# One GpSimd power instruction for the inverse root of the head norms

### Which function is being tuned?

```python
def _norm(x):
    return jnp.sqrt(jnp.sum(x * x, axis=-1, keepdims=True)).clip(EPS)
def logmap0(x):
    n = _norm(x)
    return jnp.arctanh(jnp.clip(n, EPS, MAX_TANH_ARG)) * x / n
def expmap0(v):
    n = _norm(v)
    return jnp.tanh(n) * v / n
def plin(x, w, b):
    return expmap0(logmap0(x) @ w + b)
def _to_heads(p):
    B, S, _ = p.shape
    t = logmap0(p).reshape(B, S, H, HD) * (BETA_H / BETA_N)
    return expmap0(jnp.transpose(t, (0, 2, 1, 3)))
...
q = _to_heads(plin(xm, w_q, b_q))
k = _to_heads(plin(xm, w_k, b_k))
v = _to_heads(plin(xm, w_v, b_v))
qt, kt, vt = (logmap0(q), logmap0(k), logmap0(v))
scores = jnp.einsum('bhqd,bhkd->bhqk', qt, kt) / math.sqrt(HD)
attn = jax.nn.softmax(scores, axis=-1)
```

### What does the change do?

One instruction on GpSimd raises the 170 clamped sums to the power -0.5. VectorE signals with `norm2_s` that they are there, and waits for `factor_s`. The exponent is a column that GpSimd fills at the start. GpSimd's wait for `zero_s` stands now for all six of its fills, ahead of the power.

```diff
+        minus_half = sb("minus_half", [P, 1])
...
+            pool_v.memset(minus_half[:, :], -0.5).then_inc(q["zero_s"], 1)
...
-            pool.wait_ge(q["zero_s"], 3)
+            pool.wait_ge(q["norm2_s"], 1)
+            pool.wait_ge(q["zero_s"], 6)
+            pool_v.tensor_tensor(factor[:, :], norm2[:, :], minus_half[:, :].to_broadcast([P, n_heads + n_all]), ALU.pow).then_inc(q["factor_s"], 1)
             pool.wait_ge(q["head_s"], 1)
...
             link(v.tensor_reduce(norm2[:, n_heads:], norm2[:, 0:n_heads].rearrange("p (i h) -> p i h", h=H), AXX, ALU.add))
-            ts(norm2[:, :], norm2[:, :], EPS * EPS, ALU.max)
-            rsqrt(factor[:, :], norm2[:, :])
+            v.tensor_scalar(norm2[:, :], norm2[:, :], EPS * EPS, None, ALU.max).then_inc(q["norm2_s"], 1)
+            dve.wait_ge(q["factor_s"], 1)
             ts(factor[:, n_heads:], factor[:, n_heads:], RATIO * MAX_ARTANH, ALU.mult, RATIO, ALU.min)
```

More of the change, by code:

```diff
@@ L191, in adaln_ffn_kernel @@
         names = """x_in_s ada_in eye_in pre_in post_in local_in layer_in_0 layer_in_1 out_s eyes zero_s
-        cond_rep_s ada_mm ada_s dve_step ln_num ln_den xn_s xT_mm hT_s hsq_s hn_mm cut_s ucut_s u_pool qkv_mm u_s usq_s head_s v_s kq_f_s high_s split_s late_split_s
+        cond_rep_s ada_mm ada_s dve_step ln_num ln_den xn_s xT_mm hT_s hsq_s hn_mm cut_s norm2_s factor_s ucut_s u_pool qkv_mm u_s usq_s head_s v_s kq_f_s high_s split_s late_split_s
         qT_mm kT_mm qT_act qT_dve kT_act kT_dve scores_mm probs_s pv_mm oraw_s oturn_mm otok_s oT_mm oT_s wo_mm asq_s gated_s tanh_in tanh_s a_s
```

### Where does the old version spend its time?

How to read it: one execution, slowest core, us unless ns; L and a number is a source line. 1 busy time by engine, 2 the same in 40 slices (tenths; PEclk the granted TensorE clock), 3 DMA queues, 4 the chain that set the end, 5 groups by cost and what they waited for, 6 DMA issues and landing times.

```text
span 158.2 us, 2669 instructions; the slowest of 8 cores (155.2 to 158.2 us)
## 1 busy us (share of the span) xinstructions
PE 132.4 (84%) x937; PEld 77.3 (49%) x937; DVE 109.4 (69%) x436; ACT 73.2 (46%) x201; POOL 33.4 (21%) x38
## 2 busy tenths in 40 slices
PE   0198799999997899799989909999899964999984
PEld 0134443533344343286434307968584422888573
DVE  0886999912224898748839996576865999466883
ACT  3012454699981311043138903376145991365440
POOL 8200214930000000000019752000003974000000
PEclk9999999999999999999999985799999996599999
DMA  6799980000000000000000000000000000000001
GB/s 107 208 293 343 321 306 30 4 0 0 4 2 0 4 2 0 0 0 0 0 0 4 0 2 0 0 4 0 0 0 4 2 0 0 0 0 4 2 0 33
DMA packets 1837, 6.64 MB, mean 42 GB/s; under 512 B 160, under 2 KB 1056, under 8 KB 1568
## 3 DMA queue, kind: packets, MB, share of 16 engines
q1 hardware_dynamic: 1824, 6.48, 13.7%
HBM read 6.35 MB, written 0.13 MB: 41 GB/s over the span
## 4 chain that ended last, share of the span: by engine, by line
PE 52%; DVE 36%; issue 4%; DMA 4%; ACT 2%; POOL 1%; SPq 0%; DVEq 0%; ACTq 0%
PE bank L392 6%; DVE room L1160 5%; PE bank L500 5%; PE bank L520 4%; PE bank L574 4%; DMA pack_ada<-in_ada 4%; PE bank L313 4%; PE bank L379 3%; PE bank L527 3%; PE bank L553 2%; PE bank L537 2%; PE bank L580 2%; DVE root L1179 2%; PE bank L510 2%; DVE norm_sq L1174 2%
## 5 line engine op out<-in xcount | busy, mean ns | idle before, releaser
L313 PE MATMUL bank<-eye_h 128*128 128x512 f16 x197 | 46.2, 385 | 1.8 <-DVE room L958 1.0
L313 PEld LDWEIGHTS bank<-eye_h 128*128 128x128 f16 x197 | 19.2, 100 | 26.3 <-issue 3.7
L291 POOL TENSOR_TENSOR room<-room,rope_l 128x512 f32<-128x512 f32 x8 | 11.9, 1510 | 75.1 <-ACT room L709 75.1
L685 ACT ACTIVATE room<-bank 128x1024 f32<-128x1024 f32 (+1 forms) x20 | 15.8, 865 | 1.4 <-PE bank L379 1.4
L500 PE MATMUL bank<-pack_eye,room 128*128 128x128 f32 x32 | 7.8, 423 | 8.1 <-DVE room L1196 8.1
L500 PEld LDWEIGHTS bank<-pack_eye,room 128*128 128x128 f32 x32 | 6.6, 225 | 10.0 <-DVE room L1196 9.1
L392 PE MATMUL bank<-room,v_aug 128*32 128x256 f32 (+1 forms) x160 | 10.9, 348 | 0.0
L1160 DVE TENSOR_TENSOR room<-room,rope_l 128x512 f32<-128x512 f32 x8 | 9.4, 1173 | 0.0
L740 ACT ACTIVATE p_loc<-bank,less_max 128x128 f32<-128x128 f32 x24 | 6.4, 398 | 4.8 <-DVE less_max L1201 4.8
L1018 DVE COPY o_raw<-bank 128x256 f32<-128x256 f32 (+1 forms) x5 | 1.9, 372 | 8.9 <-PE bank L392 8.8
L299 POOL TENSOR_TENSOR room<-room 128x512 f32<-128x512 f32 x4 | 6.8, 1724 | 1.7 <-DVE room L1160 1.7
(11 more groups left out here) (248 smaller groups left out, 275.8 us busy)
## 6 DMA issues: line engine op xcount, KB each, us to landing
pack_layer<-in_layer SPq DMA_DIRECT2D x1, 1625.0 KB, 17.5
pack<-in_layer SPq DMA_DIRECT2D x1, 1625.0 KB, 21.3
pack_local<-in_local SPq DMA_DIRECT2D x1, 896.0 KB, 12.4
pack_post<-in_post SPq DMA_DIRECT2D x1, 706.0 KB, 9.9
pack_pre<-in_pre SPq DMA_DIRECT2D x1, 640.0 KB, 7.4
pack_ada<-in_ada SPq DMA_DIRECT2D x1, 387.5 KB, 5.9
x_in<-in_x SPq DMA_DIRECT2D x1, 256.0 KB, 3.1
out<-x_layer SPq DMA_DIRECT2D x2, 64.0 KB, 1.6
```

The source lines that it names most:

```text
L291: pool_v.tensor_tensor(qk_cross[:, t, part].rearrange("p (h a d) -> p h a d", h=LH, a=2), raw[:, :, ::-1, :], rope_l[:, l, 2 + k, t, :].re ...
L313: mm(bk(spare), eye_h[:, :], eye_h[:, :].unsqueeze(1).to_broadcast([P, 4, P]), start=True, stop=True)
L685: ac(probs[:, n % 3, :, 0:width], bank[:, 2 * (n % 2):2 * (n % 2) + 2, 0:width], ACT.Exp, scale=2.0 ** (-2 * EXP_SCALE_BITS) / math.sqrt(H ...
```

### How long did it take before?

| | us |
|---|---|
| median of 3 runs (lowest to highest) | 159.94 (159.85 to 160.23) |
| profiled execution: span of its slowest core, core 2 | 158.2 |
| spans of all cores | 155.2 to 158.2 |
| VectorE busy | 109.4 (69%) |
| TensorE busy, fillers included | 132.4 (84%) |
| ScalarE busy | 73.2 (46%) |
| GpSimd busy | 33.4 (21%), 38 instructions |

### What happened to the run time?

Slower: a run takes 16.4% more time than it did.

| | before | after |
|---|---|---|
| median, us (lowest to highest) | 160.08 (159.85 to 160.55), 4 runs | 186.58 (186.16 to 186.90), 4 runs |
| ratio after to before, 95% interval | | 1.1637 (1.1600 to 1.1675) |
| span of core 2 in the profiled execution | 158.2 | 184.9 |
| GpSimd busy | 33.4 | 60.8 |
| mean granted clock of TensorE on core 2 | 0.957 | 0.889 |

The changed kernel is 16% slower, by 26.5 us. (The ratio and its interval use only the executions in the faster of the chip's two states, and need not equal the ratio of the medians.) The changed instruction answers for nearly all of it, and what follows from its length for the rest. First VectorE's timeline of the kernel after, from the clamp on, which answers to the earlier trace rows; the columns are start, length (both us), engine, line, operation, output and input, and in the bracket the idle time before it with what ended it.

The account below looks back on a forecast made before the run. VectorE was taken to bound the kernel: 4.7 us with signals in place of 2.42 adds 2.3 us, taken as 2.1 after some delay returns. Forecast 162.0 us, range 159.4 to 165.0.

Parts of the forecast that it names:

- That the root lies on the path: VectorE's seven dependent root steps, clamp to first use, take 2.42 us; nothing else runs there, and queries and keys wait.
- The price of the power: GpSimd's power over 170 elements: seven passes of about 0.64 us each, scaled from its multiply, 4.5 us.
- The signals: Hand-overs from VectorE to GpSimd and back around the power: 0.2 us for both together.
- The small return of 0.2 us: Small waits at the late GpSimd product and filler matmuls absorb some delay: 2.1 us taken instead of 2.3.
- an idle TensorE with a falling clock: Opposite tail: TensorE idle from 24.95 for several microseconds, its granted clock dropping from 1.00; no separate size given.
- That even a cheap power gains little: Power at 1.3 us, gap 1.5: TensorE's fillers cap the gain at 0.57 us, ending at 159.4; faster by over 0.3%: 0.20.

### Why the prediction had the direction right and the size wrong

**The main cause.** The kernel became 26.5 us slower (186.58 us against 160.08) because one GpSimd power over 170 elements in each partition takes 27.47 us, and VectorE, ScalarE and TensorE all wait for it. It replaced seven dependent VectorE steps; with the signals the gap between the clamp and the first use of the root grew from 2.42 to 27.58 us. Split into 10 and 160 elements, the power took 1.97 and 25.83 us, which is 159 ns an element and 0.375 us an instruction. With a product in its place, everything else the same, the instruction took 0.47 us. So it is the arithmetic of the power, not the engine's start, the signals or the broadcast exponent.

**That the root lies on the path: right.** The prediction said that nothing else runs on VectorE meanwhile, and that queries and keys wait. Of the 26.86 us by which the first score matmul moved, 25.16 are the longer gap between the clamp and the first use of the root. This made the direction right for any price of the instruction above about 2.2 us (2.42 less 0.2 for the signals).

**The price of the power: the step that failed.** The prediction had no row with a power. It took GpSimd's multiply, scaled it to 0.64 us for 170 elements, and counted the power as seven such passes because VectorE's coarse root has seven: 4.5 us. The power takes 6.1 times that. The base was fair (the product took 0.47 us), but the factor was a guess: the power cost 58 products, not seven. It was taken from the steps of VectorE's hand-made root and from the thought that a power is a logarithm, a product and an exponential, each of them short; no run shows how GpSimd forms a power. The range reached only 3 us above the forecast of 162.0, and its upper end, 165.0, lay 21.6 us under the measured median. Without a row for the operation, a range far wider on the slow side would have been in place; what the rows did support was the break-even of about 2.2 us.

**The signals: right.** 0.2 us was put for both together; the trace has 0.08 there and 0.03 back.

**The small return of 0.2 us: wrong in sign.** The prediction took 0.2 us off for waits that the delay would absorb. In fact the path from the first use of the root to the first score matmul grew by 1.99 us, from 6.33 to 8.32, on core 2, the slowest, and by 0.6 to 1.2 us on the others. TensorE stood idle for 25.35 us, and its granted clock was at the half level, 1.2 GHz, when work came back. In the timeline the ten fillers needed 4.25 us from their first to the first transpose behind them, and the mean clock of the stretch was 0.62. With 112 more fillers in the gap the clock stayed at 1.00, the full 2.4 GHz, and the stretch was 6.33 us again. The prediction did name an idle TensorE with a falling clock, but only as a tail without a price. The Trainium skill (TensorE: Matmul & The Clock Gate, Part 1, "What's actually happening") has these two levels, by how busy TensorE has been; the trace agrees. The granted clock was 0.50 from 50.01 to 54.26 us. From 51.70 to 53.83 us the weight loads come every 0.42 to 0.43 us, against 0.217 us a filler (30.17 over 139) in the kernel with the gap filled:

```profile
51.70 0.15 PEld L317 LDWEIGHTS bank<-eye_h 128*128 128x128 f16 x1 [0.28 <-issue]
52.12 0.15 PEld L317 LDWEIGHTS bank<-eye_h 128*128 128x128 f16 x1 [0.28 <-issue]
```

What the slow clock stretched was above all the ten fillers themselves. VectorE's row of the kernel after for what the first transposes read ends at 52.67 us:

```profile
51.99 0.68 DVE L989 TENSOR_TENSOR room<-room 128x512 f16<-128x512 f32 x1
```

The transposes start only at 54.26, behind the last filler; in the kernel before they started 0.06 us after the same row ended (27.79 and 27.85). From the first use of the root to the transposes it is 4.84 us against 3.30 before, which is 1.54 of the 1.99 us. What the kernel would take with fewer fillers there was not run.

**That even a cheap power gains little: right, with the cap mis-sized.** The prediction said that the fillers would limit what a faster root can gain to 0.57 us, the sum of two idle times in TensorE's rows. With a product in the power's place, the fillers did become the limit, but the first scores came 1.01 us sooner after the clamp. The idle times are too small a measure, since a group's listed length holds the end of its last matmul: 27 and 10 fillers are listed with 6.00 and 2.33 us, together 8.33, yet with the product 37 in one row took 8.00 from their start to the next instruction (18.75 to 26.75). From the start of the fillers to the transposes it was 8.90 us before (18.95 to 27.85), so the slack was 0.90. With the product the time was 0.9873 (0.9847 to 0.9898) of the kernel before, on the same chip; the part of this gain beyond 1.01 us stays unexplained.

One more rival is a payment for the first use of the power. The Trainium skill (GPSIMD Engine Reference, section 2.1, "Instruction dispatch") says that the first call to a freshly loaded GpSimd kernel also pays about 6 us for loading its code, in a gap without an instruction of its own. No such payment shows here: with the power split, its first instruction took 1.97 us in all and started 0.08 us after the clamp had ended. Whether the code of the power had to be loaded at all, no run shows.

### What carries over to other kernels?

Count the time of an instruction on a waiting path, not the number of instructions: here one power on GpSimd replaced seven VectorE steps and took 11 times as long. Before moving a transcendental operation to another engine, time that operation at that size by itself; the multiply on the same engine was 58 times too low here. Where TensorE waits behind such an instruction, look at its granted clock in the stretch after the wait too, as it added 0.6 to 2.0 us to the 25 here, and at fillers that stand between the wait and the work: at the half clock they held it up.

### What did the runs show of the hardware?

- A GpSimd power (exponent -0.5, float32, 128 partitions) costs 159 ns for each element of a partition and 0.375 us an instruction (1.97 us for 10, 25.83 for 160, 27.47 for 170). A product of the same form took 0.47 us for 170.
- A second operand that is one column, broadcast over 170 elements, did not slow GpSimd's product: 0.47 us, 2.8 ns an element, as much for each element as this kernel's adds of 256 elements with no broadcast operand (0.727 us each in the same run).
- From the end of a VectorE instruction to the start of the GpSimd instruction that waits for it the traces have 0.07 to 0.14 us, and 0.03 us the other way.
- After 25.35 us of idleness TensorE took up its work at the half clock (granted 0.50 for the next 4.25 us on core 2); kept busy in the gap by matmuls that nobody reads, it was at 1.00 throughout.
